# Soft mixture of experts, dispatch: slot sums as three fp32r products with the tokens as stationary operand

## The chip, the cores and the metric

The kernel runs on one core of a Trainium2 chip. The metric is the device time of one execution in microseconds. The engines are named as in the profile: PE is TensorE's matmul and PEld its weight load, DVE is VectorE, ACT is ScalarE, POOL is GpSimd, SP is SyncE, which here issues DMAs.

## What is computed

The program is two layers of a network on 8 sequences of 512 tokens with 128 channels, in fp32. A soft mixture of experts (soft MoE) stands before and behind the first attention, so it is computed twice. The part that matters is its dispatch, per sequence b:

```python
xn = rmsnorm(x, norm_gamma)
sn = rmsnorm(slot_embeds, slot_norm_gamma)
logits = jnp.einsum('bnd,esd->bnes', xn, sn)
dispatch = jax.nn.softmax(logits, axis=1)
combine = jax.nn.softmax(logits.reshape(b, n, e * s), axis=-1)
slots = jnp.einsum('bnd,bnes->besd', xn, dispatch)
```

There are 8 experts of 64 slots, so 512 slots. dispatch is normed over the 512 tokens of a slot, combine over the 512 slots of a token. Behind it the experts (two layers with a gelu) work on slots, and their output is weighted with combine.

## The kernel before

`dispatch` (from line 673) handles one sequence per step, and a step is software-pipelined over three sequences. `steps` (line 714) calls each engine's own `step(b, s, work)` for b = 0 to 9. The letters in `work` say which parts a step has: N norms the tokens of sequence b + 2, Z turns and splits those of b + 1, L computes logits and exponentials of b, T turns the probabilities of b - 1 and sums its slots, S finishes the slots of b - 2. Steps 2 to 5 have all of them (NZLTS, in a loop), step 0 has NZL, step 1 NZLT, step 6 ZLTS, step 7 LTS, step 8 TS and step 9 S.

Each engine runs its own list of instructions in program order and is tied to the others by semaphores alone; the order is written by hand. Within a step, k runs from 0 to 7. For k below 4, logits k are a tile of 128 slots by 512 tokens (for dispatch), from 4 on a tile of 128 tokens by 512 slots (for combine).

- TensorE (line 951): turn_tokens of b + 1 (four transposes, L882). Then for each k: logits (three fp32r products of 128x128 by 128x512, L894 to L896 or L899 to L901) into one of four banks `ring`; at k = 4 turn_slots of b - 2 (four transposes, L948); turn_probs of b - 1 (four transposes of 128x128, L921) into one of the two banks `turn_ring`; for k from 4 on slot_sums (L935), four fp32 products of 128x128 by 128x128, each in two passes, with the turned probabilities as stationary operand and `z_kept` as moving operand.
- VectorE (line 811): for each k the row maximum of the logits (L777). At k = 0 rows_of scales the slot sums of b - 2 by 1/total (L797, four of 128x128), at k = 2 zt_low, at k = 3 normed, at k = 5 slots_of (L805 and L807), from k = 4 on the copy of a turned combine tile (L789). At the end of the step the reciprocals (L782, L784).
- ScalarE (line 860): for each k the exponential with its sum (L850, followed by a small read of the accumulator); for k below 4 the copy of a turned dispatch tile (L858); at k = 0 zt_high (L842).
- GpSimd (line 734): one copy z_kept of the normed tokens per sequence (L743).

Turn 0 of a step waits for exponential 3 of the step before (L907), logits k wait for the exponential four places back (L890), the turns wait for the copy of the turn two places back. A value is split for fp32r in two parts: high is the value cast to fp32r, low is the rest; three products hi x hi, hi x lo, lo x hi stand for one product in fp32.

## Time and profile before

| | |
|---|---|
| median of 3 runs | 2056.18 us (2055.09 to 2056.32) |
| profiled execution | 2057.62 us, its span 2055.8 us |
| TensorE busy | 1893.8 us (92%) |
| VectorE busy | 1754.0 us (85%) |
| ScalarE busy | 1450.0 us (71%) |
| GpSimd busy | 152.2 us (7%) |
| mean granted clock of TensorE | 0.974 |
| dispatch, first stage | 18 to 150 us |
| dispatch, second stage | 905 to 1037 us |

The granted clock is the share of TensorE's full rate of 2.4 GHz that the chip let it have; 0.5 is the other level, 1.2 GHz. Matmuls overlap in the pipeline, so the distance between the starts of two groups tells what a group costs, not the length that is shown for it. A row of the timeline gives the start, the length, the engine, the line, the operation with its output and inputs, and the count of merged instructions; in brackets stands how long the engine had been idle and who ended that. The two dispatch stages are the same code with other buffers.

### The profile page before, as it was taken

Reading aid. Unit: us, or ns where it says so; the run is one execution under the profiler, and the core shown is the slowest. Engines: PE = TensorE matmul, PEld = TensorE weight load, DVE = VectorE, ACT = ScalarE, POOL = GpSimd, SP = SyncE. Lnnn points to the kernel's source line nnn. Section 1 sums busy time; section 2 is a strip of 40 time slices with the busy share of each in tenths; the row PEclk is TensorE's granted clock in tenths of the full one; section 3 lists DMA queues with packets and bytes.
Section 4 is the critical chain, followed back from the end, with each engine's and each line's share of the span. In section 5 each row is a group of like instructions: output and inputs, shape, how many; then the busy total and the mean of one; then the engine's idle time right before and its main releaser. Section 6 shows DMA issues by size and latency. Waiting matters only on the chain. (4 is left out here: it accounts for less than half of the span.)

```text
span 2055.8 us, 44854 instructions
## 1 busy us (share of the span) xinstructions
PE 1893.8 (92%) x13345; PEld 1479.9 (72%) x13345; DVE 1754.0 (85%) x5188; ACT 1450.0 (71%) x3812; POOL 152.2 (7%) x132
## 2 busy tenths in 40 slices
PE   4989899999999999979988796999999999999699
PEld 3877777777777777757868575677777777777477
DVE  6877799999999999967776798999999999999787
ACT  3647378778778777755563784778787787787587
POOL 0002300000000000000030331000000000000042
PEclk9999999999999999989999898999999999999799
DMA  2002100000000000000020320000000000000042
GB/s 69 1 1 70 51 11 6 8 8 3 11 6 5 11 6 5 1 21 1 1 62 1 114 82 26 12 4 8 8 3 11 7 4 11 6 5 1 13 112 82
DMA packets 68894, 44.65 MB, mean 22 GB/s; under 512 B 9280, under 2 KB 61584, under 8 KB 68752
## 3 DMA queue, kind: packets, MB, share of 16 engines
q1 hardware_dynamic: 68752, 43.15, 7.4%
q14 instruction: 101, 0.83, 0.1%
q8 instruction: 41, 0.67, 0.1%
HBM read 32.56 MB, written 2.10 MB: 17 GB/s over the span
## 5 line engine op out<-in xcount | busy, mean ns | idle before, releaser
L457 ACT ACTIVATE a_prob<-a_prob,a_neg_max 128x512 f32<-128x512 f32 (+3 forms) x1024 | 571.4, 562 | 246.4 <-DVE a_neg_max L533 246.4
L533 DVE CUSTOM_DVE_ANT_0 a_prob<-bank,a_rel 128x512 f32<-128x512 f32 (+3 forms) x1024 | 430.4, 485 | 9.5 <-issue 9.4
L381 PE MATMUL bank<-ident,a_prob 128*128 128x128 f32 x2560 | 374.4, 277 | 21.5 <-DVE a_prob L562 10.3
L381 PEld LDWEIGHTS bank<-ident,a_prob 128*128 128x128 f32 x2560 | 290.8, 141 | 111.4 <-ACT a_pt L462 45.0
L562 DVE TENSOR_SCALAR a_prob<-a_prob,a_inv 128x512 f32<-128x512 f32 (+3 forms) x1024 | 314.7, 381 | 4.5
L398 PE MATMUL bank<-a_pt,a_v 128*64 128x512 f32 (+3 forms) x2048 | 303.9, 439 | 0.0
L398 PEld LDWEIGHTS bank<-a_pt,a_v 128*64 128x64 f32 x2048 | 135.2, 136 | 153.3 <-issue 119.5
L462 ACT COPY a_pt<-bank 128x512 f32<-128x512 f32 x384 | 218.6, 570 | 4.0 <-PE bank L381 4.0
L457 ACT ACTIVATION_READ_ACCUMULATOR a_prob<-a_prob,a_neg_max 128x1 f32 x1024 | 198.3, 194 | 0.0
L342 PE MATMUL bank<-a_k_pair,a_q_pair 64*128 64x512 f32 (+3 forms) x1024 | 180.6, 345 | 7.9 <-DVE a_k_pair L549 7.9
L540 DVE COPY a_pt<-bank 128x512 f32<-128x512 f32 x256 | 174.9, 683 | 5.8 <-PE bank L381 5.7
L346 PE MATMUL bank<-a_k_pair,a_q_pair 64*128 64x512 f32 (+3 forms) x1024 | 168.1, 319 | 0.0
L350 PE MATMUL bank<-a_k_pair,a_q_pair 64*128 64x512 f32 (+3 forms) x1024 | 167.8, 319 | 0.0
L544 DVE TENSOR_TENSOR a_q_pair<-bank,a_q_pair 128x512 fp32r<-128x512 f32 x128 | 88.5, 691 | 92.2 <-ACT a_q_pair L466 92.2
L850 ACT ACTIVATE s_prob<-bank,s_neg_max 128x512 f32<-128x512 f32 x128 | 89.8, 702 | 97.0 <-DVE s_neg_max L777 96.9
L411 PE MATMUL bank<-a_wo,a_av_t 128*128 128x128 f32 x1024 | 135.7, 275 | 2.7 <-ACT a_av_t L478 2.7
L303 PE MATMUL bank<-pair_hi,a_w_split 128*128 (+1 forms) x256 | 123.4, 482 | 4.1 <-DVE a_neg_max L533 4.1
L411 PEld LDWEIGHTS bank<-a_wo,a_av_t 128*128 128x128 f32 x1024 | 124.4, 192 | 3.7 <-ACT a_av_t L478 3.7
L342 PEld LDWEIGHTS bank<-a_k_pair,a_q_pair 64*128 64x128 f32 x1024 | 99.8, 186 | 35.8 <-issue 29.1
L777 DVE TENSOR_REDUCE s_neg_max<-bank 128x1 f32<-128x512 f32 x128 | 86.2, 686 | 37.8 <-PE bank L901 23.8
L1914 DVE TENSOR_TENSOR t_hid_lo<-t_hid,t_hid_hi 128x512 fp32r<-128x512 f32 x128 | 102.4, 845 | 16.7 <-ACT t_hid_hi L1778 16.4
L346 PEld LDWEIGHTS bank<-a_k_pair,a_q_pair 64*128 64x128 f32 x1024 | 100.1, 187 | 5.0
(294 smaller groups left out, 3726.7 us busy)
## 6 DMA issues: line engine op xcount, KB each, us to landing
t_w<-in_L_ffn_w SPq DMA_DIRECT2D x64, 256.0 KB, 3.7
early<-in_L_ffn_w SPq DMA_DIRECT2D x32, 256.0 KB, 3.0
a_xt_seq<-pair_hi SPq DMA_DIRECT2D x64, 64.0 KB, 1.8
a_xt_seq<-pair_lo SPq DMA_DIRECT2D x64, 64.0 KB, 1.9
x_tokens<-in_L_attn_x SPq DMA_DIRECT2D x4, 512.0 KB, 7.2
out<-x_tokens SPq DMA_DIRECT2D x8, 256.0 KB, 2.4
early<-in_L_attn_w_qkv SPq DMA_DIRECT2D x2, 512.0 KB, 4.8
a_wo<-in_L_attn_w_out SPq DMA_DIRECT2D x2, 512.0 KB, 4.5
```

Source lines behind the costliest of these rows:

```text
L303: pe.matmul(to[:], hi, xh, start=True, stop=False)
L342: pe.matmul(score_at(u, i), q_pair[rows, ring, 0, P * i:P * i + P], k_pair[rows, ring, 0, 0:P * (i + 1)], start=True, stop=False)
L346: pe.matmul(score_at(u, i), q_pair[rows, ring, 1, P * i:P * i + P], k_pair[rows, ring, 0, 0:P * (i + 1)], start=False, stop=False)
L350: ins = pe.matmul(score_at(u, i), q_pair[rows, ring, 0, P * i:P * i + P], k_pair[rows, ring, 1, 0:P * (i + 1)], start=False, stop=True)
L381: ins = pe.transpose(turn_to[c][:, col:col + P], prob[:, ring, u, src:src + P], ident[:])
L398: ins = pe.matmul(zs[0][DH * u:DH * u + DH, P * j:T], v[:, p // 4, j, col:col + DH], pt[:, ring, at:at + T - P * j], start=j == 0, stop=j ...
L411: ins = pe.matmul(ys[1][:, P * i:P * i + P], av_t[:, P * i:P * i + P], wo[:, p], start=True, stop=True)
L457: nc.scalar.activation(tile, tile, ACT.Exp, bias=neg_max[:, ring, o:o + 1], scale=-1.0, accum_out=total[:, ring, o:o + 1]).then_inc(s_e, 1)
L462: nc.scalar.copy(pt[:, k % 2, 512 * c:512 * c + 512], turn_to[c][:]).then_inc(s_ta, 1)
L533: nc.vector.tensor_tensor_reduce(out=prob[:, ring, u, at:at + size], in0=score_at(u, i), in1=rel[:, T - size:T], scale=-slope, scalar=-MAS ...
L540: nc.vector.tensor_copy(pt[:, k % 2, 512 * c:512 * c + 512], turn_to[c][:]).then_inc(s_td, 1)
L562: ins = nc.vector.tensor_scalar(tile, tile, inv[:, ring, o:o + 1], None, ALU.mult)
```

## The change

The slot sums change sides: the tokens become the stationary operand, split in z_hi and z_lo by GpSimd, and the turned dispatch probabilities (128 tokens by 512 slots) become the moving operand, split by ScalarE (dispatch_high) and VectorE (dispatch_low). For each of four tiles of tokens there are three fp32r products of 128x128 by 128x512, which sum up in one bank over the four tiles. The sums come out with channels on the partitions, which is how slots_of wants them, so rows_of and turn_slots are gone. As a slot's 1/total can no longer be applied to a row of sums, ScalarE scales the dispatch probabilities by it in SBUF before they are turned (scale_slots, four per step, at k = 6 and 7), and turn 0 waits for these. The reciprocal is split in two (invert_slots at k = 4). The copies of combine tiles go from VectorE to ScalarE. In VectorE's order slots_of moves to k = 1, zt_low to k = 3, normed to k = 5; in ScalarE's order zt_high moves to k = 2. The dispatch tiles lie in `spare`, which is free in this stage but for its first part.

The diff:

```diff
--- before.py
+++ after.py
@@ -692,22 +692,24 @@
         st = stats_buffers(core, ctx, pre + "_st")
         gammas, emb_hi, emb_lo = core.gammas, core.emb_hi, core.emb_lo
         z = sb("z", [P, 2, TT, D])
-        z_kept = sb("z_kept", [P, 2, TT, D])
+        z_hi, z_lo = sb("z_hi", [P, 2, TT, D], F32R), sb("z_lo", [P, 2, TT, D], F32R)
         zt_hi, zt_lo = (spare[:, 0, h].rearrange("p (s t) -> p s t", t=T) for h in range(2))
         neg_max = sb("neg_max", [P, 2, 2 * TT])
         total = sb("total", [P, 2, 2 * TT])
         inv = sb("inv", [P, 2, 2 * TT])
         prob = sb("prob", [P, 2, 2 * TT, T])
-        disp = sb("disp", [P, TT, SLOTS])
-        slot_rows = sb("slot_rows", [P, ST, D])
+        disp_hi, disp_lo = (spare[:, 1 + h].rearrange("p a c -> p (a c)").rearrange("p (t s) -> p t s", t=TT)
+                            for h in range(2))
 
         s_early = sem("experts_in")
         s_stat, s_chain, s_var, s_root = sem("stats"), sem("chain"), sem("var"), sem("root")
-        s_z, s_kept, s_zm, s_zh, s_zl = sem("z_ready"), sem("z_kept"), sem("z_turned"), sem("zt_hi"), sem("zt_lo")
+        s_z, s_zm, s_zh, s_zl = sem("z_ready"), sem("z_turned"), sem("zt_hi"), sem("zt_lo")
+        s_kh, s_kept = sem("z_hi"), sem("z_lo")
         s_l, s_max, s_exp = sem("logits"), sem("max"), sem("probs")
+        s_slot_inv, s_scaled = sem("slot_inv"), sem("dispatch_scaled")
         s_inv, s_half = sem("inv_ready"), sem("half_inv")
-        s_t, s_dc, s_cc = sem("probs_turned"), sem("dispatch_copied"), sem("combine_copied")
-        s_sl, s_rows, s_slt = sem("slots_summed"), sem("slot_rows"), sem("slots_turned")
+        s_t, s_dh, s_dl, s_cc = sem("probs_turned"), sem("dispatch_hi"), sem("dispatch_lo"), sem("combine_copied")
+        s_sl = sem("slots_summed")
         s_slh, s_slc = sem("slots_hi"), sem("slots_lo")
         s_seen = sem("z_seen")
 
@@ -740,7 +742,9 @@
 
                         pool.wait_ge(s_sl, b - 1)
                     pool.sem_inc(s_seen, 1)
-                    nc.gpsimd.tensor_copy(z_kept[:, s], z[:, s]).then_inc(s_kept, 1)
+                    nc.gpsimd.tensor_copy(z_hi[:, s], z[:, s]).then_inc(s_kh, 1)
+                    pool.wait_ge(s_kh, b + 1)
+                    nc.gpsimd.tensor_tensor(z_lo[:, s], z[:, s], z_hi[:, s].bitcast(F32), ALU.subtract).then_inc(s_kept, 1)
 
                 keep(0, 0)
                 keep(1, 1)
@@ -750,7 +754,6 @@
 
             @block.vector
             def _(dve):
-                start_at_one(dve, s_slc)
                 norm_chain(core, dve, Links(dve, s_chain), st, ALL, s_var, s_root, 1, rms=True)
 
                 def normed(b, s):
@@ -777,31 +780,26 @@
                     nc.vector.tensor_reduce(neg_max[:, s, k:k + 1], ring[k % 4][:], AX, ALU.max,
                                             negate=True).then_inc(s_max, 1)
 
+                def invert_slots(b, s):
+                    dve.wait_ge(s_exp, 8 * b + TT)
+                    nc.vector.reciprocal(inv[:, s, 0:TT], total[:, s, 0:TT]).then_inc(s_slot_inv, 1)
+
                 def invert(b, s):
                     dve.wait_ge(s_exp, 8 * (b + 1))
-                    nc.vector.reciprocal(inv[:, s], total[:, s]).then_inc(s_inv, 1)
+                    nc.vector.reciprocal(inv[:, s, TT:2 * TT], total[:, s, TT:2 * TT]).then_inc(s_inv, 1)
                     dve.wait_ge(s_inv, b + 1)
                     nc.vector.tensor_scalar(half_inv[:, bass.ts(b, TT)], inv[:, s, TT:2 * TT], 0.5, None,
                                             ALU.mult).then_inc(s_half, 1)
 
-                def combine_copy(b, r):
-                    dve.wait_ge(s_t, 8 * b + r + 1)
-                    nc.vector.tensor_copy(combine_t[:, b, r - TT], turn_ring[r % 2][:]).then_inc(s_cc, 1)
-
-                def rows_of(b, s):
+                def dispatch_low(b, r):
+                    dve.wait_ge(s_dh, TT * b + r + 1)
+                    nc.vector.tensor_tensor(disp_lo[:, r], turn_ring[r % 2][:], disp_hi[:, r].bitcast(F32),
+                                            ALU.subtract).then_inc(s_dl, 1)
+
+                def slots_of(b):
 
                     dve.wait_ge(s_sl, b + 1)
-                    if not isinstance(b, int) or b > 0:
-                        dve.wait_ge(s_slt, b)
-                    for t in range(ST):
-                        ins = nc.vector.tensor_scalar(slot_rows[:, t], sums[:, P * t:P * t + P], inv[:, s, t:t + 1],
-                                                      None, ALU.mult)
-                    ins.then_inc(s_rows, 1)
-
-                def slots_of(b):
-
-                    dve.wait_ge(s_slt, b + 1)
-                    at = turned[:].rearrange("p (e s) -> p e s", e=E_SLOT)
+                    at = sums[:].rearrange("p (e s) -> p e s", e=E_SLOT)
                     nc.vector.tensor_scalar(slots_hi[:, :, b], at, gammas[:, 0:1], None, ALU.mult).then_inc(s_slh, 1)
                     dve.wait_ge(s_slh, b + 1)
                     nc.vector.scalar_tensor_tensor(out=slots_lo[:, :, b], in0=at, scalar=gammas[:, 0:1],
@@ -812,16 +810,16 @@
                     for k in range(2 * TT):
                         if "L" in work:
                             maximum(b, s, k)
-                        if "S" in work and k == 0:
-                            rows_of(b - 2, s)
-                        if "Z" in work and k == 2:
+                        if "T" in work and k < TT:
+                            dispatch_low(b - 1, k)
+                        if "S" in work and k == 1:
+                            slots_of(b - 2)
+                        if "Z" in work and k == 3:
                             zt_low(b + 1, 1 - s)
-                        if "N" in work and k == 3:
+                        if "L" in work and k == 4:
+                            invert_slots(b, s)
+                        if "N" in work and k == 5:
                             normed(b + 2, s)
-                        if "S" in work and k == 5:
-                            slots_of(b - 2)
-                        if "T" in work and k >= TT:
-                            combine_copy(b - 1, k)
                     if "L" in work:
                         invert(b, s)
 
@@ -850,21 +848,34 @@
                     nc.scalar.activation(prob[:, s, k], ring[k % 4][:], ACT.Exp, bias=neg_max[:, s, k:k + 1],
                                          scale=1.0, accum_out=total[:, s, k:k + 1]).then_inc(s_exp, 1)
 
-                def dispatch_copy(b, r):
+                def dispatch_high(b, r):
                     if r == 0 and (not isinstance(b, int) or b > 0):
 
                         act.wait_ge(s_sl, b)
                     act.wait_ge(s_t, 8 * b + r + 1)
-                    nc.scalar.copy(disp[:, r], turn_ring[r % 2][:]).then_inc(s_dc, 1)
+                    nc.scalar.copy(disp_hi[:, r], turn_ring[r % 2][:]).then_inc(s_dh, 1)
+
+                def combine_copy(b, r):
+                    act.wait_ge(s_t, 8 * b + r + 1)
+                    nc.scalar.copy(combine_t[:, b, r - TT], turn_ring[r % 2][:]).then_inc(s_cc, 1)
+
+                def scale_slots(b, s, k):
+                    act.wait_ge(s_slot_inv, b + 1)
+                    nc.scalar.mul(prob[:, s, k], prob[:, s, k], inv[:, s, k:k + 1]).then_inc(s_scaled, 1)
 
                 def step(b, s, work):
                     for k in range(2 * TT):
                         if "L" in work:
                             exponentials(b, s, k)
                         if "T" in work and k < TT:
-                            dispatch_copy(b - 1, k)
-                        if "Z" in work and k == 0:
+                            dispatch_high(b - 1, k)
+                        if "T" in work and k >= TT:
+                            combine_copy(b - 1, k)
+                        if "Z" in work and k == 2:
                             zt_high(b + 1, 1 - s)
+                        if "L" in work and k >= 6:
+                            scale_slots(b, s, 2 * k - 12)
+                            scale_slots(b, s, 2 * k - 11)
 
                 zt_high(0, 0)
                 steps(step, act.Fori)
@@ -876,8 +887,6 @@
                     if not isinstance(b, int) or b > 0:
 
                         pe.wait_ge(s_zl, b)
-                    if not isinstance(b, int) or b > 2:
-                        pe.wait_ge(s_slc, 1 + b - 3)
                     for t in range(TT):
                         ins = pe.transpose(turned[:, P * t:P * t + P], z[:, s, t], ident[:])
                     ins.then_inc(s_zm, 1)
@@ -904,7 +913,7 @@
                 def turn_probs(b, s, r):
 
                     if r == 0:
-                        pe.wait_ge(s_exp, 8 * b + TT)
+                        pe.wait_ge(s_scaled, TT * (b + 1))
                     if r == TT:
                         pe.wait_ge(s_exp, 8 * b + 2 * TT)
 
@@ -912,7 +921,7 @@
                         if not isinstance(b, int) or b > 0:
                             pe.wait_ge(s_cc, TT * b + r - 1)
                     elif r < 6:
-                        pe.wait_ge(s_dc, TT * b + r - 1)
+                        pe.wait_ge(s_dl, TT * b + r - 1)
                     else:
                         pe.wait_ge(s_cc, TT * b + r - 5)
                     rows = 0 if r < TT else TT
@@ -922,31 +931,19 @@
                                            prob[:, s, rows + k, col:col + P], ident[:])
                     ins.then_inc(s_t, 1)
 
-                def slot_sums(b, s, k):
-
-                    if k == 0:
-                        pe.wait_ge(s_dc, TT * (b + 1))
+                def slot_sums(b, s, t):
+
+                    pe.wait_ge(s_dl, TT * b + t + 1)
+                    if t == 0:
                         pe.wait_ge(s_kept, b + 1)
                         if not isinstance(b, int) or b > 0:
 
-                            pe.wait_ge(s_rows, b)
-                    cols = slice(P * k, P * k + P)
-                    for t in range(TT):
-                        ins = pe.matmul(sums[:, cols], disp[:, t, cols], z_kept[:, s, t], start=t == 0,
-                                        stop=t == TT - 1)
-                    if k == ST - 1:
+                            pe.wait_ge(s_slc, b)
+                    pe.matmul(sums[:], z_hi[:, s, t], disp_hi[:, t], start=t == 0, stop=False)
+                    pe.matmul(sums[:], z_lo[:, s, t], disp_hi[:, t], start=False, stop=False)
+                    ins = pe.matmul(sums[:], z_hi[:, s, t], disp_lo[:, t], start=False, stop=t == TT - 1)
+                    if t == TT - 1:
                         ins.then_inc(s_sl, 1)
-
-                def turn_slots(b, after_tokens):
-                    pe.wait_ge(s_rows, b + 1)
-
-                    if after_tokens:
-                        pe.wait_ge(s_zl, b + 4)
-                    else:
-                        pe.wait_ge(s_slc, 1 + b)
-                    for k in range(ST):
-                        ins = pe.transpose(turned[:, P * k:P * k + P], slot_rows[:, k], ident[:])
-                    ins.then_inc(s_slt, 1)
 
                 def step(b, s, work):
                     if "Z" in work:
@@ -954,8 +951,6 @@
                     for k in range(2 * TT):
                         if "L" in work:
                             logits(b, s, k)
-                        if "S" in work and k == TT:
-                            turn_slots(b - 2, "Z" in work)
                         if "T" in work:
                             turn_probs(b - 1, 1 - s, k)
                         if "T" in work and k >= TT:
```

## Rows read from the trace of the kernel before

**Rows 1.** Windows of both dispatch stages: busy us (count) of each engine, PEclk, DMA, GB/s.
```profile
60.00:90.00 30.00, 29.28 (x201) 24.77 (x200) 24.26 (x51) 16.46 (x42) 1.23 (x2) 1.00 0.00 1
...
950.00:980.00 30.00, 29.25 (x205) 24.98 (x202) 25.16 (x53) 16.46 (x42) 1.23 (x2) 1.00 0.00 1
```

**Rows 2.** Waits of TensorE, 18 to 125 us: total, times, longest.
```profile
PE bank L921 <- ACT s_disp L858: 2.8, 7, 1.0
```

**Rows 3.** Timeline (start, length, engine, line), second half of a step, TensorE.
```profile
60.65 0.60 PE L921 MATMUL bank<-ident,s_prob 128*128 128x128 f32 x4
...
61.09 1.06 PE L935 MATMUL bank<-s_z_kept,s_disp 128*128 128x128 f32 x8
...
61.90 0.48 PE L899 MATMUL bank<-emb_hi,a_w_split 128*128 128x512 f32 x1
```

**Rows 4.** Timeline, first half of the next step, TensorE.
```profile
66.05 0.60 PE L882 MATMUL bank<-ident,s_z 128*128 128x128 f32 x4
...
66.41 0.47 PE L894 MATMUL bank<-a_w_split,emb_hi 128*128 128x512 f32 x1
...
67.19 0.60 PE L921 MATMUL bank<-ident,s_prob 128*128 128x128 f32 x4
...
67.54 0.48 PE L894 MATMUL bank<-a_w_split,emb_hi 128*128 128x512 f32 x1
```

**Rows 5.** Timeline of the same steps, VectorE and ScalarE.
```profile
60.85 0.69 DVE L777 TENSOR_REDUCE s_neg_max<-bank 128x1 f32<-128x512 f32 x1 [1.14 <-PE bank L901]
...
61.46 0.74 DVE L805 TENSOR_SCALAR pair_hi<-bank,gammas 128x512 f32 x1
...
61.58 0.69 ACT L850 ACTIVATE s_prob<-bank,s_neg_max 128x512 f32<-128x512 f32 x1 [2.00 <-DVE s_neg_max L777]
...
62.33 0.75 DVE L807 SCALAR_TENSOR_TENSOR pair_lo<-bank,gammas,pair_hi 128x512 f32 x1
...
68.11 0.69 ACT L850 ACTIVATE s_prob<-bank,s_neg_max 128x512 f32<-128x512 f32 x1 [1.69 <-DVE s_neg_max L777]
...
68.79 0.58 ACT L858 COPY s_disp<-bank 128x512 f32<-128x512 f32 x1
...
69.26 0.60 ACT L842 CAST a_w_split<-bank 128x512 fp32r<-128x512 f32 x1
...
70.26 0.68 DVE L769 TENSOR_TENSOR a_w_split<-bank,a_w_split 128x512 fp32r<-128x512 f32 x1
...
70.86 0.68 DVE L777 TENSOR_REDUCE s_neg_max<-bank 128x1 f32<-128x512 f32 x1
...
71.46 1.10 DVE L763 TENSOR_SCALAR s_z<-x_tokens,s_st_mean,s_st_rstd 128x128 f32 x4
...
72.48 0.68 DVE L777 TENSOR_REDUCE s_neg_max<-bank 128x1 f32<-128x512 f32 x1
```

**Rows 6.** Timeline: first transposes of steps 1 and 8, last VectorE instruction of the stage.
```profile
37.09 0.60 PE L921 MATMUL bank<-ident,s_prob 128*128 128x128 f32 x4
...
138.09 1.04 PE L921 MATMUL bank<-ident,s_prob 128*128 128x128 f32 x8
...
149.09 0.75 DVE L807 SCALAR_TENSOR_TENSOR pair_lo<-bank,gammas,pair_hi 128x512 fp32r<-128x512 f32 x1
```

**Rows 7.** Timeline, step 0: last product of logits 3.
```profile
32.40 0.40 PE L896 MATMUL bank<-a_w_split,emb_lo 128*128 128x512 f32 x1
```

**Rows 8.** Timeline of ScalarE, 168 to 176 us, in the experts: a cast from SBUF.
```profile
167.61 0.62 ACT L1086 CAST s_hid_hi<-s_hid 128x512 fp32r<-128x512 f32 x1
...
168.12 0.70 ACT L1079 ACTIVATE s_hid<-bank,b_t 128x512 f32<-128x512 f32 x1
```

**Rows 9.** TensorE's timeline around 1241 us, and its window by half microseconds.
```profile
1241.33 0.79 PE L1691 MATMUL bank<-t_hid_lo,t_w_hi 128*128 128x512 f32 x1 [2.11 <-DVE t_hid_lo L1914]
...
1247.00:1247.50 0.50, 0.50 (x3) 0.40 (x2) 0.46 (x2) 0.00 (x1) 0.00 (x0) 0.55 0.00 0
```

**Rows 10.** Timeline at the start of the experts: VectorE beside GpSimd.
```profile
151.19 0.98 DVE L1100 TENSOR_TENSOR s_w_lo<-early,s_w_hi 128x512 fp32r<-128x512 f32 x1
...
151.71 1.58 POOL L1025 TENSOR_TENSOR s_w_lo<-early,s_w_hi 128x512 fp32r<-128x512 f32 x1
```

## The prediction

> **What bounds the kernel now.** Read first the windows of the two dispatch stages: TensorE is busy 29.3 us of 30 at the full clock, VectorE 24 to 25, ScalarE 16.5 [rows 1]. The waits of TensorE add up to 2.8 us on turns of probabilities in the whole first stage [rows 2]; ScalarE and VectorE wait for it. So TensorE's own queue sets the time here. Then read the timeline of one step: in its second half a slot is three logits products (0.78 us from first start to the next group), four transposes (0.44) and four slot sums in eight passes (0.81), 2.03 together [rows 3, 4]; in its first half 0.78 + 0.35 = 1.13; turning the tokens takes 0.36 [rows 4]. With turn_slots (0.44, four transposes again) that is 0.36 + 4 x 1.13 + 0.44 + 4 x 2.03 = 13.4 us. The step's real length is the distance from the first transpose of step 1 to that of step 8, (138.09 - 37.09) / 7 = 14.43 [rows 6]; about 1.0 is small stalls. The stage ends with slots_lo at 149.09 + 0.75 = 149.84.
>
> **The change part by part.** *TensorE.* Four products of three fp32r matmuls have the shape of logits: 0.78 each instead of 0.81; the transposes before them cost 0.35 instead of 0.44, and the logits after them lose their restart (0.70 for 0.78). That is 1.83 for 2.03 per slot, 0.8 per step; turn_slots saves 0.44. TensorE alone would need 1.24 us less per step. The fp32 sums were cheap already: 0.1 us per pass of 128 columns against 0.23 for 512 columns.
>
> *VectorE.* Gone: rows_of and four combine copies. New: four dispatch_low of 128x512, read from PSUM like zt_low (0.69, the next starts after 0.60 [rows 5]), and one small reciprocal. Busy time falls by about a microsecond. *ScalarE.* New: four combine copies (0.47 from start to start, as its dispatch copies [rows 5]) and four scalings from SBUF to SBUF (nearest row a cast, 0.51 to the next start, 0.62 long [rows 8]): 3.9 us more per step, 11.6 in all. By busy time no engine is past the old 14.43. *Moved:* zt_high behind high 2 and zt_low behind low 3, normed behind maximum 5; zt_low is paid in the ring below, zt_high stands on ScalarE while low 2 runs, and its reader is the next step. SP's queue (four loads at the stage's start) is not touched, and no DMA is added. The order of the queues decides.
>
> *The ring of waits in the first half.* I name the operations by their place k in the step: maximum, exponential, turn (the four transposes), high (dispatch_high), low (dispatch_low), combine, scaling. VectorE's queue holds maximum k, low k, maximum k+1. low k waits for high k; ScalarE's queue holds exponential k ahead of high k; exponential k waits for maximum k. So every k is one serial circle, with nothing beside it: maximum 0.69 + 0.04 to the exponential, 0.68 to high, 0.58 + 0.04 to low, 0.60 to the next maximum = 2.63 us [rows 5], where TensorE needed 1.13. Before, no operation of VectorE waited for a dispatch copy. Queued behind a waiting low are the next maximum, slots_of, zt_low; TensorE waits in turn: turn 4 for low 2, turn 5 for low 3. From the step's first transpose: 0.66 until it is done and 0.04 to high 0, then 0.62 to low 0, 0.60 to maximum 1, 2.03 to low 1, 0.60 to slots_of (0.87 + 0.67 = 1.54), 2.03 to low 2, 0.60, 2.03 to low 3, 0.60 to zt_low, 0.60 to maximum 4: 11.95 us.
>
> *The second half.* Counted from maximum 4, on ScalarE: exponential 4 at 0.73, combine 1.41, exponential 5 1.88, combine 2.56. Exponential 6 waits for maximum 6, which now stands behind normed (0.60 + 0.27 + 0.60 + 1.02 = 2.49, ready 3.22). Then combine 3.90, two scalings 4.37 and 4.88, exponential 7 5.39, combine 6.07, scalings 6.54 and 7.05, which ends at 7.67; the next step's first transpose, which now waits for the last scaling and no longer for exponential 3, goes at 7.73. TensorE's work of this stretch, behind low 3, fits: logits 6 are done by 1.7, needed by 2.49. Maximum 0 and exponential 0 of the next step (7.56) are in time for high 0. Step: 11.95 + 7.73 = 19.68 us, +5.25 on 14.43.
>
> *Ends.* In step 0 logits 3 are done at 32.80 [rows 7]; maximum 3, zt_low, maxima 4 and 5, normed, maxima 6 and 7 follow (7 done at 38.23); exponential 6 37.67, two scalings, exponential 7 39.37, two scalings, first transpose 41.24 for 37.09. Step 1 has no slots_of (-1.54, but high 0 waits 0.25 longer for exponential 0): 18.39. Steps 2 to 5: 78.72. Step 6 lacks normed: 19.49. Step 7 lacks zt_low too: 18.89. First transpose of step 8: 41.24 + 135.49 = 176.73. Drain: low 0 1.32 later, low 1, slots_of, low 2 (done 181.5), four turns and sums at 1.13 with the last product read at 186.2, slots_of 1.62: 187.85. The serial chain of rows, turned slots and slots that closed the old stage is down to slots_of, but the later lows use that up. One stage: 187.85 - 149.84 = +38.0; the second has the same rows and shapes [rows 1]: +76.0.
>
> *TensorE's clock.* It would stand idle about 2.8 us behind logits 4 in every step, and do one turn and one product in the 5.5 us before turn 4. In the trace a wait of 2.11 us, after a thin stretch, left the clock at its 1.2 GHz level, and it was full again only at 1247.0 to 1247.5 [rows 9]. If it falls here in every step, only the second half has work to lose: logits 6 come up to 1.5 us late. Lower bound 0 (it holds, or is back before logits 6). I take 0.6 a step, between the two since TensorE is dense again from turn 4 on: 14 x 0.6 = 8.4. The Trainium skill (TensorE: Matmul & The Clock Gate, Part 1: The HAM clock gate) says that the throttled clock is the default and that activity releases it. By that rule a starved TensorE loses the full rate; without it the sum would be 8.4 lower.
>
> *GpSimd.* One copy (0.6) becomes a cast and a subtraction (its nearest row 1.58 [rows 10]), behind the last sum of a step; the product that needs them comes over 10 us later. VectorE runs its reciprocals and maximum 0 beside them. Bounds: nothing, or the 0.29 by which a VectorE subtraction beside GpSimd was long (0.98 against 0.69 [rows 5, 10]), 4 us in 14 steps. I take nothing: maximum 0 is not last there. The Trainium skill (SBUF — State Buffer, on the shared port pair) says that a VectorE instruction with two SBUF inputs and a GpSimd one exclude each other; dispatch_low has one of its inputs in PSUM, so by that rule it is free too, and the sum stays.
>
> **The sum.** Against the profiled execution of 2057.62 us (span 2055.8): + 76.0 + 8.4 = 2142.0; the median of the runs is 1.4 lower, so 2141.
>
> **The rivals.**
> A, the forecast: the ring of waits, clock lost in part. 2132 (clock holds) to 2155 (1.5 a step). Chance 0.80.
> B, the clock stays down: at 1.2 GHz TensorE's groups take about double (an estimate from the two levels). Turn 4 starts when low 2 is done, 3.1 us ahead of maximum 4; four slots of 3.66 and the tokens' 0.72 put the next first transpose at 12.3 behind maximum 4 instead of 7.73, and it is done 0.6 later: 5.1 us a step, 14 x 5.1 = 71, 2204. Against it: then it is busy nearly all the time, and such stretches ran at the full clock [rows 1]. Chance 0.06.
> C, the ring costs less: ScalarE and VectorE overlap by more than the rows show, or exponential and high lie closer, 0.3 us off each of four circles and 0.2 off each scaling: 2.0 a step, 28 off: 2113 with A's share for the clock. For it: the hand-overs are read from single places of the trace. Against it: they lie within one step and fit together there. Chance 0.09.
> D, the other side: TensorE remains the bound. This needs low k to be ready without holding up maximum k+1, so that the circle is at most TensorE's 1.13 a slot; then 1.24 us a step, 14 steps, and about 1.5 at each end are gained: 2036. With only the late first transpose left (0.9 of the 1.24 given back) it is about 2048. It decides from a circle of 2.63 - 5.25 / 4 = 1.3 us downwards; the rows give 2.63. For it speaks that TensorE is at its limit now and no engine's busy total exceeds a step. Chance 0.04; no change, by a balance of the two, 0.01.
>
> **How the numbers follow.** The likeliest is A, 2141. The range takes A, half of C and some of B: 2118 to 2172. A measurement of this kernel can tell about 0.2% from no change. Slower is A, B and C, 0.95; faster D, 0.04.
>
> **What would show it.** Right: in the dispatch windows TensorE busy falls to some 60 to 70%; exponentials and dispatch_low wait for each other; from first transpose to first transpose 19.7 to 21 us; turn 4 and turn 5 wait for dispatch_low, turn 0 for the scaled probabilities; other stages unchanged in length. Wrong: a step under 17 us, the maximum k+1 starting ahead of low k's wait, scalings not near 0.5 us, or GpSimd named in a wait.

## The result, and the profile after

The changed kernel takes 2158.97 us (median of 4 runs, 2156.32 to 2160.79), the kernel before beside it 2055.64 us: a ratio of 1.050, 95% interval 1.048 to 1.052. The spans of the profiled executions are 2158.8 and 2055.8 us, so 103.0 us are to be found; the forecast had 84.4 (2142.0 on 2057.6).

Windows of both dispatch stages after (us, then busy us and count of PE, PEld, DVE, ACT and POOL, granted clock, DMA, GB/s):

```profile
18.00:197.00 179.00, 126.61 (x576) 97.41 (x576) 96.39 (x188) 104.77 (x234) 15.02 (x16) 0.86 0.02 6
964.00:1143.00 179.00, 126.24 (x576) 97.04 (x576) 96.59 (x189) 106.12 (x235) 15.01 (x16) 0.83 0.02 6
```

TensorE, full in [rows 1], is busy 71% of a stage, and no other engine over 60%. With no engine full, they must be waiting for each other. The waits of the first stage, 18 to 190 us (total, times, longest), say who for whom:

```profile
ACT s_prob L848 <- DVE s_neg_max L780: 57.9, 39, 3.7
DVE a_w_split L796 <- ACT a_w_split L856: 41.8, 29, 3.2
PE bank L930 <- DVE a_w_split L796: 25.7, 16, 2.8
PE bank L930 <- ACT s_prob L864: 16.2, 8, 3.2
```

Exponentials wait for maxima, dispatch_low for dispatch_high, and turns for dispatch_low and for the scaled probabilities; TensorE's waits for turns, 2.8 us in [rows 2] (18 to 125 us) and 3.3 in the whole stage before, have become some 42. One turn of the circle in the timeline of step 4, VectorE and then ScalarE:

```profile
102.23 0.69 DVE L796 TENSOR_TENSOR a_w_split<-bank,a_w_split 128x512 fp32r<-128x512 f32 x1 [1.37 <-ACT a_w_split L856]
102.84 0.68 DVE L780 TENSOR_REDUCE s_neg_max<-bank 128x1 f32<-128x512 f32 x1
104.84 0.69 DVE L796 TENSOR_TENSOR a_w_split<-bank,a_w_split 128x512 fp32r<-128x512 f32 x1 [1.32 <-ACT a_w_split L856]
```

```profile
103.56 0.69 ACT L848 ACTIVATE s_prob<-bank,s_neg_max 128x512 f32<-128x512 f32 x1 [1.36 <-DVE s_neg_max L780]
...
104.23 0.58 ACT L856 CAST a_w_split<-bank 128x512 fp32r<-128x512 f32 x1
```

Low 0 at 102.23, maximum 1 at 102.84, exponential 1 at 103.56, high 1 at 104.23, low 1 at 104.84: 2.61 us, in which VectorE and ScalarE take turns and neither works beside the other. TensorE in the same step:

```profile
100.92 0.65 PE L930 MATMUL bank<-ident,s_prob 128*128 128x128 f32 x4 [1.66 <-ACT s_prob L864]
...
109.73 1.12 PE L930 MATMUL bank<-ident,s_prob 128*128 128x128 f32 x4 [2.79 <-DVE a_w_split L796]
...
111.07 0.63 PE L943 MATMUL bank<-a_w_split,s_z_lo 128*128 128x512 f32 x1
...
114.48 0.43 PE L943 MATMUL bank<-a_w_split,s_z_lo 128*128 128x512 f32 x1
...
121.58 0.65 PE L930 MATMUL bank<-ident,s_prob 128*128 128x128 f32 x4 [1.67 <-ACT s_prob L864]
```

Turn 4 comes after 2.79 us of waiting and runs at the 1.2 GHz level (four transposes 1.12 us long, not 0.60; a product 0.63, not 0.4); by 114.5 the clock is full. Turn 4 runs at that level in four of the first stage's seven steps. From turn 0 to the next it is 20.66 us. The ends of the stage, to be set beside 37.09, 138.09 and 149.09 in [rows 6]:

```profile
39.86 0.47 PE L930 MATMUL bank<-ident,s_prob 128*128 128x128 f32 x1 [3.17 <-ACT s_prob L864]
...
182.87 1.97 PE L930 MATMUL bank<-ident,s_prob 128*128 128x128 f32 x8 [2.72 <-ACT s_prob L864]
...
191.82 0.63 PE L943 MATMUL bank<-a_w_split,s_z_lo 128*128 128x512 f32 x1
```

```profile
196.10 0.75 DVE L805 SCALAR_TENSOR_TENSOR pair_lo<-bank,gammas,pair_hi 128x512 fp32r<-128x512 f32 x1
```

The first stage ends at 196.85, 47.0 us later than before; the second takes 46.8 more in the same manner. That leaves 9.2 us, and they are in a place that the change doesn't touch: the first attention. Its 64 reciprocals on VectorE run from 258.90 to 888.31 us before (629.4) and from 305.80 to 947.08 after (641.3). VectorE's timeline at a turn of its loop, before:

```profile
362.66 0.69 DVE L533 CUSTOM_DVE_ANT_0 a_prob<-bank,a_rel 128x512 f32<-128x512 f32 x1 [0.97 <-issue]
```

and after:

```profile
405.33 0.52 DVE L577 BATCH_NORM_STATS2 tile_stats<-x_tokens  x2 [0.30 <-issue]
...
410.04 0.69 DVE L533 CUSTOM_DVE_ANT_0 a_prob<-bank,a_rel 128x512 f32<-128x512 f32 x1 [0.99 <-issue]
...
412.42 0.69 DVE L533 CUSTOM_DVE_ANT_0 a_prob<-bank,a_rel 128x512 f32<-128x512 f32 x1 [1.69 <-issue]
```

"Issue" is time in which the engine waited for nothing that the profile shows. One more gap of 1.5 to 1.7 us stands at each of six turns; with the small ones that is 11.4 us of idle time more, nearly all of the attention's +11.9. The second attention is 633.2 us for 632.9. The ledger: 47.0 + 11.9 + 46.8 - 2.7 (elsewhere) = 103.0.

### The profile page after: what moved, and what is told of

It reads as the page before. It is cut to its first block and busy times, and to the rows that moved or that the text cites. A ratio compares the mean times of both kernels' runs of the same rounds, so it can differ in the third digit from the quotient of the medians.

```text
span 2158.8 us, 44176 instructions
## 1 busy us (share of the span) xinstructions
PE 1913.6 (89%) x12961; PEld 1477.0 (68%) x12961; DVE 1745.5 (81%) x5140; ACT 1522.5 (71%) x3940; POOL 171.8 (8%) x148
## 5 line engine op out<-in xcount | busy, mean ns | idle before, releaser
L381 PE MATMUL bank<-ident,a_prob 128*128 128x128 f32 x2560 | 374.1, 277 | 19.9 <-DVE a_prob L562 9.9
L930 PE MATMUL bank<-ident,s_prob 128*128 128x128 f32 x512 | 96.5, 323 | 84.1 <-ACT s_prob L864 32.3
L930 PEld LDWEIGHTS bank<-ident,s_prob 128*128 128x128 f32 x512 | 72.6, 165 | 120.7 <-issue 38.5
L342 PEld LDWEIGHTS bank<-a_k_pair,a_q_pair 64*128 64x128 f32 x1024 | 101.0, 187 | 38.4 <-issue 30.8
```

The lines of the kernel that those rows point to most:

```text
L342: pe.matmul(score_at(u, i), q_pair[rows, ring, 0, P * i:P * i + P], k_pair[rows, ring, 0, 0:P * (i + 1)], start=True, stop=False)
L381: ins = pe.transpose(turn_to[c][:, col:col + P], prob[:, ring, u, src:src + P], ident[:])
L930: ins = pe.transpose(turn_ring[r % 2][:, P * k:P * k + P], prob[:, s, rows + k, col:col + P], ident[:])
```

## The experiments

Unless said otherwise the diffs are against the changed kernel. The kernel before gave 2054 to 2056 us beside them.

**Opening the circle.** One subtraction goes one place down.

```diff
-                        if "T" in work and k < TT:
-                            dispatch_low(b - 1, k)
+                        if "T" in work and 0 < k <= TT:
+                            dispatch_low(b - 1, k - 1)
```

> The changed kernel with one edit: on VectorE's queue the subtraction that makes the low part of turned tile k stands behind maximum k+1 and no longer behind maximum k, so that it doesn't hold the maximum whose exponential stands ahead of the copy that it waits for. Theory of the ring (maximum k, exponential k, copy k, subtraction k, maximum k+1, each waiting for the one before, 2.61 us a circle): the circle opens, the first half of a step falls by some 3.6 us for its exponentials and copies run back to back on ScalarE; steps of 16 to 17 us in place of 20.1 to 21.4, fourteen steps in all, so about 2108 us (2095 to 2125). Rival, that a step is bound by the scalings ahead of the first transpose or by TensorE at half clock: the steps stay within 0.7 us of the changed kernel's, 2150 to 2165 us.

2109.47 us (2106.22 to 2111.23), ratio to before 1.026. VectorE's timeline of a step:

```profile
91.24 0.69 DVE L780 TENSOR_REDUCE s_neg_max<-bank 128x1 f32<-128x512 f32 x1 [1.43 <-PE bank L905]
91.85 0.68 DVE L796 TENSOR_TENSOR a_w_split<-bank,a_w_split 128x512 fp32r<-128x512 f32 x1
...
94.58 0.68 DVE L796 TENSOR_TENSOR a_w_split<-bank,a_w_split 128x512 fp32r<-128x512 f32 x1
```

Low 0 and low 1 now start without a wait; the steps are 16.5 us. From the first transpose to maximum 4 a step takes 7.3 us for 11.9, and from there to the next first transpose 9.2 us. The circle is shown: one place in one queue was worth 49.5 us, half of the loss. Not all of that is the circle itself: from 60 to 90 us TensorE now has the full clock (1.00 for 0.84 in the changed kernel), and by the kernel with the repeats below, which keeps the clock up too, 5 to 7 of the 49.5 us may be the clock.

**All three queues in another order.** The operations are the same, called from a list for each engine; the lists alone are shown (max: maximum, exp: exponential, hi and low: dispatch_high and dispatch_low, zh and zl: zt_high and zt_low, cc: combine copy, rs: slot reciprocal, inv: reciprocal and halves of the sequence before, sc: scaling, norm: normed, L: logits, T: turn, S: slot product, tok: turned tokens).

```text
VectorE  max0 slots max1 low0 max2 max3 low1 max4 rs low2 max5 low3 zl max6 inv max7 norm
ScalarE  hi0 exp0 zh hi1 exp1 exp2 exp3 hi2 exp4 hi3 sc0 sc1 exp5 cc4 cc5 sc2 sc3 cc6 exp6 cc7 exp7
TensorE  L0 L1 T0 tok T1 L2 L3 L4 T2 S0 L5 T3 S1 L6 S2 T4 T5 L7 S3 T6 T7
```

> The changed kernel with its operations in another order on the three queues and none added or taken away. VectorE: maximum 0, slots of b-2, maximum 1, low 0, maxima 2 and 3, low 1, maximum 4, the slot reciprocal, low 2, maximum 5, low 3, low part of the turned tokens, maximum 6, the reciprocal and the halves of the sequence before, maximum 7, normed. ScalarE: each scaling follows the last turned copy instead of the last exponentials (scalings 0 and 1 ahead of exponential 5, 2 and 3 behind the copies of turns 4 and 5). TensorE: two logits ahead of turn 0, and the slot products of tile t each somewhat after their low part. Theory that the change loses by its order and not by its amount of work: no queue stands in a circle, TensorE is the bound again with 1.2 us less than before, and a laid out step takes 12.1 us against 14.4 before: each stage 20 to 23 us shorter than before the change, 2010 to 2018 us, plus the 11.8 us of the first attention if they stay: 2010 to 2030 us. Rival, that the work itself is too much (ScalarE's and VectorE's instructions, the scalings): steps of over 14.4 us and 2055 us or more.

2033.97 us (2032.24 to 2036.49), 0.990 of before (0.988 to 0.992). Its window of 60 to 90 us:

```profile
60.00:90.00 30.00, 29.72 (x173) 24.52 (x172) 28.75 (x52) 29.16 (x70) 5.26 (x6) 1.00 0.00 1
```

TensorE is the bound again, at the full clock; a step is 12.73 us for 14.43 before, the stage ends at 132.97 for 149.84. The loss lay in the order and not in the amount of work. The time is 4 us above the expected 2010 to 2030, since the steps are 12.73 and not 12.1: TensorE's instructions fill them nearly without a wait. VectorE and ScalarE are at 96 and 97%, so little is left in any queue. The 1.70 us a step below the kernel before are more than the 1.24 that the change takes from TensorE by the prediction's count; the rest are small stalls that the old order had. No run gives the kernel before another order, so how much of the gain the change itself has is not shown.

**VectorE and ScalarE reordered, TensorE left.**

```text
VectorE  slots max0 inv max1 low0 max2 low1 max3 low2 max4 low3 max5 rs zl max6 norm max7
ScalarE  exp0 hi0 zh exp1 hi1 exp2 hi2 exp3 hi3 exp4 cc4 exp5 cc5 sc0 sc1 exp6 cc6 sc2 sc3 exp7 cc7
```

> The changed kernel with another order on VectorE (slots of b-2, maximum 0, the reciprocal and halves of the sequence before, maximum 1, low 0, maximum 2, low 1, maximum 3, low 2, maximum 4, low 3, maximum 5, slot reciprocal, low part of the tokens, maximum 6, normed, maximum 7) and on ScalarE (scalings 0 and 1 behind the copy of turn 5, 2 and 3 behind that of turn 6), and TensorE's queue as it is in the changed kernel. It stands between the one with one subtraction moved (2109 us) and the one with all three queues in another order (2034 us). Theory that with the circles open the rest is TensorE's own order (a slot product right behind the turned tile that it hardly waits for, one logits between turns): a laid out stage is 124 us, 4 less than before the change and 19 more than with all three queues in order; 2066 us (2050 to 2080). Rival, that TensorE's order is worth nothing: 2030 to 2040 us.

2064.53 us, 1.004 of before (1.003 to 1.006); steps of 14.14 us, TensorE busy 27.4 of 30 us. The ladder is 2159, 2109 (one subtraction), 2065 (two queues), 2034 (three). The last rung has other orders on VectorE and ScalarE too, and 2.8 of its 31 us lie in the first attention (638.3 us for 641.1), so they are not TensorE's order alone. Whether part of them is to be had with TensorE's old order, no run shows.

**The clock.** Logits 4 are computed more often than needed, in the time in which TensorE waited for low 2. The expectation says three repeats; the kernel had two (6 matmuls, 1.4 us).

```diff
-                def logits(b, s, k):
+                def logits(b, s, k, again=0):
...
+                        for _ in range(again):
+                            pe.matmul(to, zt_hi[:, s, cols], emb_hi[:], start=True, stop=False)
+                            pe.matmul(to, zt_hi[:, s, cols], emb_lo[:], start=False, stop=False)
+                            pe.matmul(to, zt_lo[:, s, cols], emb_hi[:], start=False, stop=True)
...
-                            logits(b, s, k)
+                            logits(b, s, k, 2 if "T" in work and k == TT else 0)
```

> The changed kernel with the three products of logits 4 computed three times more into the same bank ahead of the one that counts (the result is the same), in each step that also turns probabilities: 9 matmuls, 2.1 us at full clock, in the 2.8 us that TensorE waits there for the low part of turned tile 2. Theory that the idle time drops the clock and that this costs 0.4 to 0.6 us a step in front of turn 4 and slot product 0: transposes of turn 4 take 0.60 us again in place of 1.12, and 14 steps give 6 to 8 us, 2151 to 2153 us. Rival, that the half clock in that place lies beside other work: 2158 to 2161 us. If the 9 matmuls themselves ran at half clock (5.7 us) they would be late by 2.9 us a step and the time would be near 2200 us.

2154.26 us (2153.74 to 2155.86), 4.7 us less than the changed kernel and a little above the expected 2151 to 2153. The spans of the two profiled executions, 2151.7 and 2158.8, lie 7.1 apart, as the profiled one is the slowest of the changed kernel's four and the fastest of this one's. TensorE's timeline around turn 4:

```profile
108.14 0.66 PE L934 MATMUL bank<-ident,s_prob 128*128 128x128 f32 x4 [1.39 <-DVE a_w_split L796]
...
108.87 0.39 PE L947 MATMUL bank<-a_w_split,s_z_lo 128*128 128x512 f32 x1
```

The clock is full behind turn 4, and the steps are 19.9 us. From the first transpose of step 1 to that of step 8 it is 137.67 us for 143.01 in the first stage, 0.76 us a step, and 137.38 for 141.22 in the second, 0.55. All of it lies behind maximum 4: up to there a step takes 11.9 us in both kernels, and from there 8.0 us here and 8.0 to 9.3 in the changed kernel. More work on TensorE, less time.

**The scalings,** left out, alone and with the repeats.

```diff
-                            scale_slots(b, s, 2 * k - 12)
-                            scale_slots(b, s, 2 * k - 11)
...
-                        pe.wait_ge(s_scaled, TT * (b + 1))
+                        pe.wait_ge(s_exp, 8 * b + TT)
```

> The changed kernel without ScalarE's four scalings of the slot probabilities (left out: the division by their sums, so the slots are not normed); turn 0 waits for the exponentials alone. Theory that the scalings stand on the path ahead of turn 0 with 4 x 0.61 us, and that they, 0.1 us each over the forecast, are part of the miss: steps of 17.2 to 18.2 us in place of 20.5, 2.4 to 3.2 us less in each of fourteen steps, 34 to 45 us, 2114 to 2125 us. Rival, that the scalings fill time in which ScalarE would wait for the ring: less than 1 us a step, over 2145 us.

2144.07 us: neither 2114 to 2125 nor over 2145. The fourteen steps fell by 0.7 us on average, although the four scalings take 2.4 us. In the changed kernel a pair of them is 1.34 us long, and the next exponential starts 1.23 us after the pair, 0.61 for each:

```profile
117.74 1.34 ACT L864 ACTIVATE s_prob<-s_prob,s_inv 128x512 f32<-128x512 f32 x2
118.97 0.68 ACT L848 ACTIVATE s_prob<-bank,s_neg_max 128x512 f32<-128x512 f32 x1
```

> The changed kernel without the four scalings and with logits 4 computed two times more than needed (as in the kernel with the repeats, which had two of them, 6 matmuls and 1.4 us a step). It stands beside the one with the repeats alone (steps of 19.96 us at full clock) and the one without scalings alone (steps of 19.0 to 20.5 us with TensorE at half clock behind turn 4). Theory A, that the gain of the scalings was hidden there by TensorE at half clock: with the clock up the steps fall by all of the 2.4 us, to 17.5 us, 2112 to 2120 us. Theory B, that behind turn 4 TensorE's own instructions end as late as ScalarE's queue with the scalings (in the kernel with the repeats TensorE has 9.3 us from turn 4 to the end of the next logits 0, at full clock and with 1.0 us idle in it), so that without them turn 0 follows logits 0 at once and the next exponentials wait for maximum 0: 1.0 us a step, 18.9 to 19.1 us, 2138 to 2142 us.

2130.72 us, steps of 18.97 us: theory B. Turn 0 in TensorE's timeline follows logits 0 without the 1.66 us that it waited for in the changed kernel:

```profile
112.20 0.40 PE L903 MATMUL bank<-a_w_split,emb_hi 128*128 128x512 f32 x1
...
112.67 0.60 PE L933 MATMUL bank<-ident,s_prob 128*128 128x128 f32 x4
```

At full clock the scalings are worth 1.0 us a step, not 2.4. The total fell by more than theory B's 2138 to 2142, as the ends gained too: the first transpose of step 1 comes at 37.12 us for 40.51 with the repeats alone, and from the last halving of the first stage to its end it is 12.4 us for 15.5. At half clock even that 1.0 is partly hidden. Two chains of nearly one length run side by side in the second half, and cutting one gives little.

**GpSimd.** Its subtraction cut to a quarter: `tiles` is 1 from the third sequence on, and 4 for the first two.

```diff
-                    nc.gpsimd.tensor_tensor(z_lo[:, s], z[:, s], z_hi[:, s].bitcast(F32), ALU.subtract).then_inc(s_kept, 1)
...
+                    nc.gpsimd.tensor_tensor(z_lo[:, s, 0:tiles], z[:, s, 0:tiles],
+                                            z_hi[:, s, 0:tiles].bitcast(F32), ALU.subtract).then_inc(s_kept, 1)
```

> The changed kernel with GpSimd's subtraction cut to one tile of four from the third sequence on (left out: the low parts of the other three, for which older values stand). Theory that GpSimd's subtraction beside VectorE holds up VectorE only where its short halving of the reciprocals falls into it (0.82 us in place of 0.17, four times a stage) and that this lies beside other work: the halvings are 0.17 to 0.3 us again, the time falls by 0 to 2 us, 2157 to 2160 us. Rival, that GpSimd costs the forecast's 4 us a stage: 2150 us.

2157.27 us (2155.53 to 2159.72), within the runs of the changed kernel (2156.32 to 2160.79). Four halvings of VectorE in this kernel (count, busy us, mean ns):

```profile
L792 DVE TENSOR_SCALAR s_half_inv<-s_inv 128x4 f32 x4 | 0.7, 170 | 0.7 <-DVE s_inv L790 0.7
```

They take 0.17 us, as expected; what they were in the changed kernel stands below.

**The first attention.** Increments of a semaphore that nothing waits for, ahead of the steps on VectorE's queue, move what follows.

```diff
                 normed(1, 1)
+                for _ in range(23):
+                    dve.sem_inc(s_pad, 1)
                 steps(step, dve.Fori)
```

> The changed kernel with 23 semaphore increments that nothing waits for, on VectorE's queue ahead of each dispatch's first step, so that what follows has the place in VectorE's program that it had in the kernel before. Theory that the first attention's 11.8 us more come from where its loop lies in VectorE's instructions (gaps of 1.0 us at each turn of the loop before the change, 3.0 us after): the attention is as long as before, 2158.9 - 11.8 + 0.5 = 2147.5 us (2145 to 2150), and the gaps at the loop's turns are 1.0 us again. Rival, that the attention is longer for another reason (the order of its operands in memory, the clock at its start, transfers that begin later): no gain, 2158 to 2161 us.

2152.13 us (2149.88 to 2154.99), over the expected 2145 to 2150. The first attention is 629.6 us with one gap at a turn again, as the theory had it; but the second went from 633.2 to 636.9, with a second gap of its own:

```profile
1484.02 0.29 DVE L533 CUSTOM_DVE_ANT_0 a_prob<-bank,a_rel 128x128 f32<-128x128 f32 x1 [0.44 <-issue]
```

The same on the fully reordered kernel, with 25 and 39 increments and with 25 alone:

> The kernel with all three queues in another order (2034 us), with 25 increments of a semaphore that nothing waits for on VectorE's queue ahead of the first dispatch's steps and 39 ahead of the second's. Theory that the place of the attention's loop in VectorE's instructions sets 8.9 us of the first attention (638.3 us against 629.4): with 25 it is at 629.4 to 629.9 us; with 64 in all in front of the second attention, that one stays at 633.1 us if the pattern repeats every 64 instructions, and moves by up to 4 us if it doesn't. 2026 us (2023 to 2031). Rival: no gain, 2032 to 2036 us.

> As the last one, with the 25 increments ahead of the first dispatch's steps alone. Theory: first attention 629.4 to 629.9 us as there; the second has 25 instructions in front of it in place of 64, and by what it takes (633.1 us without any, 636.9 us with 46 in the changed kernel) shows how the place matters: 2026 us if it stays at 633, 2030 us if it goes to 637.

They take 2023.75 us (2023.17 to 2026.10) and 2025.54 us (2021.18 to 2025.97), as expected; 0.985 of before for both (0.983 to 0.986). The first attention takes 629.5 and 629.6 us, the second 632.8 and 633.0. These two are faster than both kernels, than the one before by 1.5% and than the changed one by 6%. Lastly the kernel before with 41 and with 233 increments:

> The kernel before, unchanged but for 41 increments of a semaphore that nothing waits for, on VectorE's queue ahead of the first dispatch's steps. The change took 23 instructions from VectorE's queue ahead of the attention, and 41 are the 64 that would make the same place if the pattern repeats every 64. Theory that the attention's 11.8 us come from the place alone and that it repeats so: the first attention takes 641 us in place of 629.4 with gaps of 1.5 us at its turns, 2067 us (2065 to 2070). If the place matters and repeats otherwise: up to 12 us longer, another place of the gaps. Rival, that something of the change itself lengthens it: no effect, 2055 to 2057 us.

> The kernel before with 233 increments of a semaphore that nothing waits for on VectorE's queue ahead of the first dispatch's steps: 23 fewer than 256, so that the attention's loop stands where it stands in the changed kernel if the pattern repeats every 128 or every 256 instructions (the one with 41 increments has ruled out 64). The increments themselves take some 5 to 10 us once. Theory that the place alone makes the gap: first attention 638 to 642 us in place of 629.4, a second gap of 1.4 to 1.7 us at each turn of its loop, 2072 to 2080 us. Rival, that it takes something of the changed program besides: first attention 629.4 to 630 us, 2060 to 2066 us.

With 41 increments it takes 2055.96 us, the first attention 629.7: no effect. With 233 it takes 2082.18 us, over the expected 2072 to 2080. The increments cost some 17 us once, and the first attention stayed at 629.1; but the second, 632.9 before, took 643.7 us, and the gap at its turns grew from 0.7 to 0.9 us to 1.8 to 2.1:

```profile
1405.53 0.69 DVE L533 CUSTOM_DVE_ANT_0 a_prob<-bank,a_rel 128x512 f32<-128x512 f32 x1 [1.89 <-issue]
```

So instructions that do nothing lengthen an attention by 10.8 us in a kernel that is otherwise the one before. The place in the queue is a cause by itself. That it is the cause of the first attention's 11.9 us rests on the padded kernels, where increments alone bring 629.5 to 629.6 us back; in the kernel before, no shift that I tried lengthens the first attention. Which places are bad stays open: both my periods (64, and 128 or 256) failed for the loop for which they were made.

## Why the prediction was right, and where not

The forecast of 2141 us was 18 short of 2159; the sign, the mechanism of the loss in the two stages and the range (2118 to 2172) held, and one step failed: the other stages did not keep their length. By its steps:

- **The ring of waits in the first half** held to the hundredths: 2.61 us for 2.63 a circle, 11.9 us for 11.95 from the first transpose to maximum 4, and opening it at one place took 49.5 us away. Rival C (a cheaper ring) and B (the clock down all the time; it was 0.86 and 0.83) are out. Rival D (TensorE remains the bound) is what the three reordered queues give; its condition, that no low holds up a maximum, was not met by the change as it stands. That its 2036 us lie so near to their 2034 is luck: these have 8.9 us of a longer first attention in them, and without it they gain some 11 us more than D had counted.
- **The second half**, 7.73 us in the forecast and 8.0 with the clock kept up, came out nearly right for a wrong reason. It was laid out on ScalarE alone, with scalings of 0.51 us; they take 0.61. But TensorE's work from turn 4 on is nearly as long, so that at the full clock all four are worth 1.0 us. The forecast without clock, 135.49 us for seven steps, stands against 137.67 measured with the clock kept up: 2.2 us a stage short.
- **TensorE's clock**: 0.6 a step forecast; 0.76 measured in the first stage, 1.1 us more in all, and 0.55 in the second. It was lost where the forecast had put it, in the second half: in step 4, behind turn 4 at half clock, maximum 6 waits 0.70 us for logits 6:

```profile
115.87 0.69 DVE L780 TENSOR_REDUCE s_neg_max<-bank 128x1 f32<-128x512 f32 x1 [0.70 <-PE bank L910]
```

- The Trainium skill (TensorE: Matmul & The Clock Gate, HAM oscillation — how this bites in real kernels) tells of a loop whose clock is throttled anew in every round, in the wait for the next round's data. The trace agrees in four of seven steps, and with the repeats in that wait the granted clock from 18 to 190 us is 0.95 in place of 0.86.
- **Ends.** The first transpose of the first stage came 1.4 us earlier than forecast. The drain took 14.0 us for 11.1, 2.9 us that the sum hadn't put there, for it charged the clock only to steps. TensorE stays at half clock in it until 193.0 us (eight transposes 1.97 us long). In the second stage of the kernel with the repeats and without scalings the same drain has the full clock and takes 11.6 us, so most of the 2.9 is the clock. The two windows, the changed kernel's and that one:

```profile
182.87:196.85 13.98, 10.84 (x44) 8.54 (x44) 5.49 (x8) 4.69 (x8) 0.00 (x0) 0.64 0.00 0
```

```profile
1102.39:1113.99 11.60, 7.30 (x45) 5.36 (x43) 5.83 (x10) 5.65 (x11) 0.00 (x0) 1.00 0.00 0
```

- Together, for the first stage: -1.4 + 2.2 + 1.1 + 2.9 = 4.8, the difference between 42.2 and 47.0. For the second the same four terms (first transpose, steps, clock, drain) are 0.2 + 1.9 - 0.4 + 2.9 = 4.6, the difference between 42.2 and 46.8.
- **"Other stages unchanged in length"** is the step that failed, and the largest single term of the miss of 18.6 us: 11.9 + 4.8 + 4.6 - 2.7 (elsewhere). I had only asked which stages share data, engines or buffers with the change, and not what shifts when instructions leave a queue ahead of a loop.
- **GpSimd at nothing** held in the total and not in the detail. In the changed kernel the halving of the reciprocals stood beside its subtraction:

```profile
98.98 1.26 POOL L747 TENSOR_TENSOR s_z_lo<-s_z,s_z_hi 128x512 fp32r<-128x512 f32 x1
...
99.45 0.82 DVE L791 TENSOR_SCALAR s_half_inv<-s_inv 128x4 f32 x1 [0.17 <-DVE s_inv L789]
```

The halving ends at 100.27, the subtraction at 100.24: VectorE was held until it ended. So it is in six of the eight steps that have halvings (0.81 to 0.93 us). Maximum 0, next in the queue, was still in time: high 0 at 101.61 waits for turn 0, which is done at 101.57.

The expected saving on TensorE fits the steps of 12.73 us with TensorE full, though no run parts it from the new order. The first price was paid by an order in which two engines hand each tile back and forth; with another order the changed kernel is 1.0% faster than the kernel before as it stands, and 1.5% with the increments.

## What to carry to other kernels

Where one engine's result is needed by a second and the second's next input stands behind that hand-over in the first one's queue, add up the circle and compare it with what the bounding engine needs for as much work; one place in a queue can be half of a large loss. Do it before counting busy time: here no engine was busy for over 71% of the longer stage. And after moving instructions, compare the length of every loop behind them, also where its code is the same.

## What the runs showed of the hardware that I had not expected

- A turn of the attention's loop costs VectorE 0.7 to 1.0 us of "issue" at best and up to 3.0 us depending on how many instructions stand ahead of it: 629.4 against 641.3 us for the first attention, 632.9 against 643.7 for the second. The Trainium skill (Advanced Engine Details and Errata, ISA Cache) says that an engine keeps two cache lines of 256 instructions each. One could guess from this that a loop whose top lies close to the end of a line needs the next one right after the jump back, which would fit two gaps a few instructions apart; but a shift worked out from 256 didn't bring the first attention's gap, so no run here shows it.
- VectorE's halving of 128x4 values, with one input in SBUF, takes 0.17 us alone and 0.81 to 0.93 us beside GpSimd's subtraction, until that ends. The Trainium skill (SBUF — State Buffer, Who interferes with whom) counts a tensor_scalar among the instructions that can take the port pair shared with GpSimd, and says that whichever comes second is blocked to the end of the first. The trace agrees.
- A scaling from SBUF to SBUF by a value per partition costs ScalarE 0.61 us from start to start, against 0.47 for a copy out of PSUM of the same size (117.27 to 117.74) and 0.51 for the cast that I had taken [rows 8].
